# One product for input projection and convolution in the block stage of a Mamba kernel

### Which function is being tuned?

```python
def _mamba(x, in_proj_w, conv_w, conv_b, x_proj_w, dt_proj_w, dt_proj_b, A_log, D, out_proj_w):
    xz = x @ in_proj_w                            # 256 -> 2 x 512
    xi, z = jnp.split(xz, 2, axis=-1)
    xc = lax.conv_general_dilated(xi.transpose(0, 2, 1), conv_w, window_strides=(1,),
                                  padding=[(D_CONV - 1, 0)], feature_group_count=D_INNER, ...)   # 4 taps, by channel
    xc = _silu(xc + conv_b[None, :, None]).transpose(0, 2, 1)
    x_dbl = xc @ x_proj_w
    dt, Bm, Cm = jnp.split(x_dbl, [DT_RANK, DT_RANK + D_STATE], axis=-1)
    dt = jax.nn.softplus(dt @ dt_proj_w + dt_proj_b)
    A = -jnp.exp(A_log)

    def step(h, inp):
        dt_t, B_t, C_t, x_t = inp
        dA = jnp.exp(dt_t[..., None] * A)
        h = dA * h + dt_t[..., None] * B_t[:, None, :] * x_t[..., None]
        y = jnp.sum(h * C_t[:, None, :], axis=-1)
        return (h, y)
    ...
x = x + _mamba(_layer_norm(x, ln1_g, ln1_b), ...)
```

### Which lines change?

Before, `xi` was computed by 8 products and 4 products of one row (the bias of the norm times `real`) for 452 tokens, copied to SBUF by ScalarE (`pxi`), and convolved by 16 products with diagonal matrices of the taps. After, the taps are multiplied into the projection's weights once (`pconv[:, j, tap, :]`), and one sum of 8 products for each of four channel groups makes the convolution from `u`. The bias goes into ScalarE's copy of `u`, and GpSimd multiplies `u` with `real` (`pool_front`). The front has four banks of its own (`unit[2]` more), the decays have three. The places of all the front's stages are given anew.

```diff
-BEFORE_ACT = [("xhat0", -16), ("xhat1", -15), ("xhat2", -14), ("xhat3", -13), ("u", -9), ("xi0", -6), ("xi1", -5),
-              ("xi2", -3), ("xi3", -1), ("xc0", 2), ("xc1", 2), ("xc2", 2), ("xc3", 2), ("dt0", 9), ("exp0", 9),
-              ("dt1", 10), ("exp1", 10), ("ln0", 11), ("dt2", 11), ("exp2", 12), ("ln1", 12), ("ln2", 13), ("dt3", 16),
-              ("exp3", 16), ("ln3", 17)]
-BEFORE_PE = [("xT", -12), ("xi0", -9), ("xi1", -8), ("conv0", -6), ("xi2", -6), ("conv1", -5), ("xi3", -4),
-             ("conv2", -3), ("conv3", -1), ("xp", 4), ("dt0", 7), ("dt1", 7), ("dt2", 7), ("sum0", 13), ("sum1", 14),
-             ("sum2", 15), ("dt3", 15), ("sum3", 19)]
...
+BEFORE_ACT = [("xhat0", -18), ("xhat1", -17), ("xhat2", -16), ("xhat3", -15), ("u", -12), ("xc0", 4), ("xc1", 4),
+              ("xc2", 4), ("xc3", 4), ("dt0", 11), ("exp0", 11), ("dt1", 12), ("exp1", 12), ("ln0", 13), ("dt2", 13),
+              ("exp2", 14), ("ln1", 14), ("dt3", 14), ("exp3", 15), ("ln2", 15), ("ln3", 16)]
+BEFORE_POOL = [("real", -11)]
+BEFORE_PE = [("xT", -13), ("conv0", -11), ("conv1", -8), ("conv2", -5), ("conv3", -1), ("xp", 5), ("dt0", 9),
+             ("dt1", 9), ("dt2", 9), ("dt3", 9), ("sum0", 15), ("sum1", 16), ("sum2", 17), ("sum3", 18)]
...
+REPLACES = {"xT0": "dt0", "xT1": "dt1", "conv0": "dt2", "conv1": "dt3", "conv2": "xT0", "conv3": "xT1",
+            "xp": "conv0", "dt0": "conv1", "dt1": "conv2", "dt2": "conv3", "dt3": "xp"}
...
-        front_bank = [bank[0], bank[1], bank[2]]
-        pdecay = [y_ps[0], y_ps[1], unit[0], unit[2]]
+        front_bank = [unit[2], bank[0], bank[1], bank[2]]
+        pdecay = [y_ps[0], y_ps[1], unit[0]]
...
+        def pool_front(pool, name, k):
+
+            r0 = batch_and_place(k)[1]
+            pool.wait_ge(*marked("u", k))
+            if k == 0:
+                pool.wait_ge(front_in, 16 * len(load_front))
+            nc.gpsimd.tensor_tensor(pu[:, :, :], pu[:, :, :], preal[:, None, r0:r0 + BLKX].to_broadcast([P, KD, BLKX]),
+                                    ALU.mult).then_inc(b_pool, 1)
...
                 for j in range(KD):
-                    last = a_.activation(pu[:, j, :], pbank[f"xT{j}", k][:, 0:BLKX], ACT.Copy, scale=g1c[:, j:j + 1])
+                    last = a_.activation(pu[:, j, :], pbank[f"xT{j}", k][:, 0:BLKX], ACT.Identity, scale=g1c[:, j:j + 1],
+                                         bias=b1c[:, j:j + 1])
                 last.then_inc(b_act, 1)
-            elif name[:2] == "xi":
-                g = int(name[2])
-                act.wait_ge(*marked(name, k))
-                if k:
-                    act.wait_ge(*marked(f"conv{g}", k - 1))
-                a_.activation(pxi[:, g, :], pbank[name, k][:, 0:BLKX], ACT.Copy).then_inc(b_act, 1)
...
-            elif name[:2] == "xi":
-                pe.wait_ge(*marked("row", 0))
-                pe.wait_ge(*marked("u", k))
-                dst = pbank[name, k][:, 0:BLKX]
-                for j in range(KD):
-                    t.matmul(dst, w_in[:, j, g * P:(g + 1) * P], pu[:, j, :], start=(j == 0), stop=False)
-                last = t.matmul(dst, pbias[:, g * P:(g + 1) * P], preal[0:1, r0:r0 + BLKX], start=False, stop=True)
             elif name[:4] == "conv":
-                pe.wait_ge(*marked(f"xi_sb{g}", k))
+                pe.wait_ge(*marked("real", k))
                 if k == 0:
                     pe.wait_ge(small_done, SMALL)
-                for tap in range(NTAP):
-                    last = t.matmul(pbank[name, k][:, 0:BLK], pconv[:, g, tap, :],
-                                    pxi[:, g, NTAP - 1 - tap:NTAP - 1 - tap + BLK], start=(tap == 0), stop=(tap == NTAP - 1))
+                for j in range(KD):
+                    for tap in range(NTAP):
+                        last = t.matmul(pbank[name, k][:, 0:BLK], pconv[:, j, tap, g * P:(g + 1) * P],
+                                        pu[:, j, NTAP - 1 - tap:NTAP - 1 - tap + BLK],
+                                        start=(j == 0 and tap == 0), stop=(j == KD - 1 and tap == NTAP - 1))
...
         load_front = [
             (w_in[:, :, 0:DI], in_proj_w[:, 0:DI].rearrange("(k p) n -> p k n", p=P)),
-            (preal[:, :], real.to_broadcast([48, PRE + HALO])),
-            (pnear[:, :], real[:, 0:NTAP - 1].to_broadcast([P, NTAP - 1])),
+            (preal[:, :], real.to_broadcast([P, PRE + HALO])),
+            (cw_row, conv_w.rearrange("d o t -> o d t").to_broadcast([P, DI, NTAP])),
         ]
...
                 divide(0)
+                pool_front(pool, "real", 0)
                 divide(1)
...
-                for g in range(DG):
-                    for tap in range(NTAP):
-                        v.tensor_scalar(pconv[:, g, tap, :], ident[:, :], cw[:, g, tap:tap + 1], None, ALU.mult)\
-                            .then_inc(small_done, 1)
+                dve.wait_ge(front_in, 16 * len(load_front))
+                for tap in range(NTAP):
+                    v.tensor_tensor(pconv[:, :, tap, :], w_in[:, :, 0:DI], cw_row[:, None, :, tap].to_broadcast([P, KD, DI]),
+                                    ALU.mult).then_inc(small_done, 1)
```

More of the change, by code:

```diff
@@ L172 @@
[L172 to L181, removed]
@@ L184 @@
-REPLACES = {"xT0": "dt1", "xT1": "dt2", "xi0": "dt3", "xi1": "xT0", "conv0": "xT1", "xi2": "xi0", "conv1": "xi1",
-            "xi3": "xi2", "conv2": "xi3", "conv3": "conv0", "xp": "conv1", "dt0": "conv2", "dt1": "conv3",
-            "dt2": "xp", "dt3": "dt0"}
+BEFORE_ACT = [("xhat0", -18), ("xhat1", -17), ("xhat2", -16), ("xhat3", -15), ("u", -12), ("xc0", 4), ("xc1", 4),
+              ("xc2", 4), ("xc3", 4), ("dt0", 11), ("exp0", 11), ("dt1", 12), ("exp1", 12), ("ln0", 13), ("dt2", 13),
+              ("exp2", 14), ("ln1", 14), ("dt3", 14), ("exp3", 15), ("ln2", 15), ("ln3", 16)]
@@ new lines @@
+BEFORE_POOL = [("real", -11)]
+BEFORE_PE = [("xT", -13), ("conv0", -11), ("conv1", -8), ("conv2", -5), ("conv3", -1), ("xp", 5), ("dt0", 9),
+             ("dt1", 9), ("dt2", 9), ("dt3", 9), ("sum0", 15), ("sum1", 16), ("sum2", 17), ("sum3", 18)]
+BEFORE_DVE = [("xp", 8), ("relu0", 11), ("relu1", 12), ("lg0", 12), ("relu2", 13), ("lg1", 13), ("relu3", 14),
+              ("lg2", 15), ("lg3", 16), ("later0", 17), ("w0", 17), ("later1", 18), ("w1", 18), ("later2", 19),
+              ("w2", 19), ("later3", 20), ("w3", 20), ("near", -9)]
@@ L312, in program @@
         pu = psb("pu", [P, KD, BLKX])
-        pxi = psb("pxi", [P, DG, BLKX])
         pxc = psb("pxc", [P, DG, BLK])
+        psoft = psb("psoft", [P, 2, DG, BLK])
+        plog, pcor = psoft[:, 0, :, :], psoft[:, 1, :, :]
+        cw_row = psoft[:, :, :, :].rearrange("p a g t -> p (a g t)")[:, 0:DI * NTAP].rearrange("p (d t) -> p d t", t=NTAP)
+        preal = psb("preal", [P, PRE + HALO])
+        pconv = psb("pconv", [P, KD, NTAP, DI])
+        pones = psb("pones", [P, BLK])
+        pdrive, plater = [psb("pdrive0", [P, DG, BLK])], [psb("plater0", [P, DG, BLK + 1])]
         pxp_all = psb("pxp", [48, 2, BLK])
         pxp = [pxp_all[:, k, :] for k in range(2)]
[L317 to L323, removed]
         psb = lambda name, shape, dt=F32: sb(name, shape, dt, steps_mem)
@@ L457, in dve_done @@
             return sum(on_dve(r) for r in range(s + 1))
-        SMALL = 2 + DG * NTAP
+        SMALL = 2 + NTAP
         def near_done(b):
-            return small_done, SMALL + (b + 1) * KD * (NTAP - 1)
+            return small_done, SMALL + (b + 1) * (NTAP - 1)
         def steps_used(n):
@@ L479, in placed @@
             return [what for _, what in sorted(todo, key=lambda t: t[0])]
-        pe_order = [(name, k) for k in range(NBLK) for name in (FIRST_PE if k == 0 else [name for name, _ in BEFORE_PE])]
-        pe_order.insert(1, ("bias", 0))
+        pe_order = [(name, k) for k in range(NBLK) for name in
+                    [name for name, _ in BEFORE_PE]]
         PE_FIRST = pe_order.index(("xT", 1))
@@ L490, in program @@
         pe_steps = [what for _, what in pe_placed]
-        READER = {"xT0": "u", "xT1": "u", "xp": "xp_sb", **{f"xi{g}": f"xi_sb{g}" for g in range(DG)},
+        READER = {"xT0": "u", "xT1": "u", "xp": "xp_sb",
                   **{f"conv{g}": f"xc{g}" for g in range(DG)}, **{f"dt{g}": f"w{g}" for g in range(DG)}}
-        pbank, before_use = {**dict(zip((("xT0", 0), ("xT1", 0), ("xi0", 0)), front_bank)), ("dt3", 0): pdecay[NDEC - 1]}, {}
+        pbank, before_use = dict(zip(("xT0", "xT1", "conv0", "conv1"), front_bank)), {}
         for k in range(NBLK):
             for use, last_ in REPLACES.items():
[L497 to L500, removed]
+                if (last_, k) in pbank or (last_, k - 1) in pbank:
+                    before_use[use, k] = last_, k if (last_, k) in pbank else k - 1
+                    pbank[use, k] = pbank[before_use[use, k]]
+                else:
+                    pbank[use, k] = pbank[use]
         SMALL_OF = (0, 1, 4, NBLK)
@@ L506, in program @@
```

(39 more changed lines are left out.)

### What did one profiled run look like?

One profiled execution on the slowest core, in us unless ns is written; L12 is line 12 of the kernel. 1 busy time (PEld: TensorE's weight loads), 2 busy tenths in 40 slices (PEclk: granted clock), 3 DMA queues, 4 the chain that ended last, 5 costly groups with the idle time before them and its releaser, 6 DMA issues. The chain is left out here.

```text
span 1018.1 us, 8986 instructions; the slowest of 8 cores (1005.4 to 1018.1 us)
## 1 busy us (share of the span) xinstructions
PE 700.1 (69%) x1956; PEld 361.4 (35%) x1956; DVE 723.3 (71%) x1759; ACT 597.1 (59%) x1123; POOL 587.0 (58%) x399
## 2 busy tenths in 40 slices
PE   0998776877777876876876876153075687587884
PEld 0344332323322322322322322031053465465653
DVE  1989049749859959769769769976689998794121
ACT  1142167567677677577577576768474856464333
POOL 1383537648657658657667567595775775562121
PEclk9988597697797797787887887565588789798888
DMA  6881201211101112111111111111111111110000
GB/s 151 203 224 41 72 9 46 55 28 38 61 30 43 50 37 46 55 27 47 55 27 47 37 35 43 42 29 47 50 34 50 51 47 46 48 42 0 1 1 21
DMA packets 44007, 51.29 MB, mean 50 GB/s; under 512 B 10542, under 2 KB 38514, under 8 KB 43954
## 3 DMA queue, kind: packets, MB, share of 16 engines
q1 hardware_dynamic: 40210, 50.55, 18.1%
q10 hardware_dynamic: 3744, 0.18, 0.3%
HBM read 49.90 MB, written 0.82 MB: 50 GB/s over the span
## 5 line engine op out<-in xcount | busy, mean ns | idle before, releaser
L656 POOL TENSOR_TENSOR pwb<-pdrive,pbrow 128x896 f32<-128x896 f32 x192 | 396.1, 2091 | 210.9 <-DVE pwb L858 192.8
L858 DVE SCALAR_TENSOR_TENSOR pwb<-y_ps,pwb 128x448 f32<-128x448 f32 x256 | 149.1, 619 | 90.4 <-ACT y_ps L727 80.1
L858 DVE SCALAR_TENSOR_TENSOR pwb<-unit,pwb 128x448 f32<-128x448 f32 x256 | 149.2, 620 | 65.9 <-ACT unit L727 54.7
L727 ACT ACTIVATE y_ps<-plater,aneg 128x448 f32<-128x448 f32 x256 | 151.5, 623 | 38.2 <-DVE pwb L858 37.5
L727 ACT ACTIVATE unit<-plater,aneg 128x448 f32<-128x448 f32 x256 | 151.7, 624 | 31.3 <-DVE pwb L858 31.3
L763 PE MATMUL bank<-pxi,pconv 128*128 128x448 f32 x256 | 113.6, 590 | 11.4 <-ACT pxc L692 6.3
L1418 POOL TENSOR_TENSOR drive<-wx,rows 128x1024 f32<-128x1024 f32 x32 | 75.7, 2366 | 36.6 <-DVE unit L1591 31.8
L756 PE MATMUL bank<-pu,w_in 128*128 128x452 f32 x128 | 75.2, 723 | 21.3 <-ACT pu L678 21.3
L780 PE MATMUL bank<-pdrive,ident 128*128 128x448 f32 x62 | 43.2, 788 | 63.1 <-DVE pcor L827 63.1
L1591 DVE TENSOR_TENSOR_SCAN unit<-unit,drive 128x512 f32<-128x512 f32 x64 | 76.3, 1220 | 12.7 <-ACT unit L1171 9.8
L685 ACT ACTIVATE pxi<-bank 128x452 f32<-128x452 f32 x32 | 17.5, 546 | 104.6 <-PE bank L757 104.6
(11 more groups left out here) (292 smaller groups left out, 1274.9 us busy)
## 6 DMA issues: line engine op xcount, KB each, us to landing
pbrow<-before_rows SPq DMA_DIRECT2D x96, 224.0 KB, 3.2
rows<-rows_scratch SPq DMA_DIRECT2D x32, 256.0 KB, 3.4
px<-in_before_dram SPq DMA_DIRECT2D x15, 448.0 KB
w_f<-in_L_attn_ffn_w_dram SPq DMA_DIRECT2D x2, 1024.0 KB
w_l<-in_L_ffn_qweights_dram SPq DMA_DIRECT2D x1, 1536.0 KB, 10.1
lora_scale<-in_L_ffn_scales_dram SPq DMA_DIRECT2D x2, 768.0 KB, 10.7
w_in<-in_L_attn_in_proj_w_dram SPq DMA_DIRECT2D x2, 512.0 KB, 8.0
w_qkv<-attn_in_proj_weight_dram SPq DMA_DIRECT2D x1, 768.0 KB
```

The lines of the kernel that those rows point to most:

```text
L656: nc.gpsimd.tensor_tensor(dst, w, row, ALU.mult).then_inc(b_wb_pool, 1)
L727: nc.scalar.activation(pdecay[q % NDEC][:, 0:BLK], plater[k % 2][:, g, 0:BLK], ACT.Exp, scale=aneg[:, g, n:n + 1]).then_inc(b_decay, 1)
L858: v.scalar_tensor_tensor(pwb[s % NWB][:, j, :], pdecay[(2 * s + j) % NDEC][:, 0:BLK], 1.0, pwb[s % NWB][:, j, :], ALU.mult, ALU.mult, accu ...
```

### How fast was the old version?

| | us |
|---|---|
| time before, median of 3 runs | 1017.72 |
| the profiled execution: its own time / its span | 1019.88 / 1018.1 |
| VectorE (DVE) busy in the span | 723.3 (71%) |
| TensorE (PE) busy | 700.1 (69%) |
| ScalarE (ACT) busy | 597.1 (59%) |
| GpSimd (POOL) busy | 587.0 (58%) |

### What was predicted before the run?

No engine was taken as full; VectorE, waiting for ScalarE's decays and GpSimd's products, carried the sum. A net 3.5 to 4 us over seven blocks, 24 to 28 us, with set-up zero, gave 991 us, range 967 to 1,014.

### Did it help?

The kernel now needs 3.8% less time.

The kernel takes 979.66 us (median of 4 runs) where it took 1018.5 us: a ratio of 0.9618, with a 95% interval of 0.9599 to 0.9637. Each median has one slow run in it (1047.72 and 992.47 us), and the ratio leaves them out. The profiled execution took 979.68 us, its longest core 977.6 us.

The account below looks back on a forecast made before the run.

Parts of the forecast that it names:

- no engine was full: Block stage, before: of 80 us a block VectorE is busy 62, ScalarE 57, GpSimd 54, TensorE 62.
- the waits of VectorE: Block stage, before: over two blocks VectorE stands 14.5 + 10.1 us for decays, 3.4 for products, about 14 a block.
- TensorE was said to be even: TensorE in a block: 28 products become 32, and 26 to 35 us of work replace 27.
- of 12.3 us of decay waits some 6 go: VectorE in a block: about 6 of 12.3 us spent waiting for ScalarE's decays disappear.
- The waits before the four projections' copies: ScalarE in a block: 8 us of waiting for TensorE before the pxi copies goes, with four copies of 0.55 us.
- the wait at `pxc`: VectorE at ScalarE's pxc between two table loads: waits 5.86 us; about half stays, since loads and pxc stay.
- 6 less 2 to 3: VectorE in a block: some 6 us of decay waits go, 2 to 3 come back; stated net 3.5 to 4.
- seven blocks: Block stage: the net 3.5 to 4 us a block counts over seven prepared blocks, 24 to 28 us.
- GpSimd was to cost VectorE: GpSimd's added 904-column product, about 2.1 us, and its wait for u take 1 to 2 us of VectorE's time.
- A decay bank less: Decay banks: ScalarE's lead shrinks by 0.6 us at each excursion, costing about 1 us a block in all.
- The set-up: Before the blocks: block 0's shorter chain stands against a larger first load and a wait behind GpSimd's division; counted zero.
- The strongest counter-case: GpSimd stalls for u, delaying products; VectorE loses 6 to 9 us a block: about 1,040 us; slower by over 2%: 0.09.

### Why was the prediction right, and which of its terms was too small?

**The main cause.** The gain is ScalarE's waiting for TensorE. ScalarE makes the decays that VectorE multiplies, and works through one fixed list; when it stood in that list before a projection, a convolution or a step size that TensorE had not finished, no decay was made. Before, it stood so for 15.4 us a block, after for 0.05 us; VectorE's wait for decays fell from 14.4 to 4.4 us a block, and the five blocks that could gain went from 75.2 to 67.5 us each, 38.5 us of the 40.5 between the two spans. It was shown from both sides. With four copies of 0.55 us put back into the new kernel at places where ScalarE had to wait for TensorE, most blocks took 75 to 76 us again and the kernel 1041.14 us. With four copies of the same size where nothing had to be waited for, the blocks of all undisturbed cores took 67.6 us. So the waits are worth the whole gain of the blocks, and the work of copying nothing. What took the waits away is parted only in part: later places alone, on the old kernel, gave about a third of the gain (1007.01 us); the fused product and the fourth bank were not tried each by itself in an order that suits it.

**Right: no engine was full, and the waits of VectorE were the price.** The forecast was 991 us, with a range of 967 to 1,014; 979.66 us were measured. TensorE was said to be even, and it was, 56.5 and 56.0 us busy a block. The forecast read an 80 us stretch as one block; a block took 75.2 us, and no engine was full in that either.

**Too small: "of 12.3 us of decay waits some 6 go".** 10.1 us a block went, of 14.4; the stretch from which 12.3 was read had less of them than the four blocks 2 to 5. One stop of ScalarE was left out of that term: it stood 4.2 us a block for the late fourth step size and its neighbours (16.8 us in four blocks). The new order makes that step size with the others; later places alone took that stop away as well (0.2 us in four blocks). The waits before the four projections' copies were set at 8 us a block and were 8.9. Each was short (at most 2.9 us), but together they are far more than the lead that ScalarE can have over VectorE: four banks of 0.62 us, 2.5 us at best by this estimate. How much of VectorE's 10.1 us came from which of these stops is not shown. Of the wait at `pxc`, ScalarE's four activations between two table loads, half was to stay; 3.82 of 5.86 us did. The net was 7.7 us a block, forecast 3.5 to 4 (its own terms, 6 less 2 to 3, make 3 to 4).

On these two table loads, the Trainium skill, "ScalarE: Activation LUTs", section "What ACT_TABLE_LOAD costs", gives 1,283 ns for the load and about 1,380 ns for a drain. The trace has the 1.28 us; but the load starts 0.01 us behind the decay before it (279.57 behind 279.56), and the next function 0.02 us behind the load (280.87 behind 280.85), so no drain is to be seen here.

**Too many: seven blocks.** Only blocks 1 to 5 had the gain. Block 0 took the convolutions of block 1 that had stood ahead of it (+3.3 us on the slowest core), and the last two prepare no projection. Fewer blocks and a larger term made 38.5 us where 24 to 28 were forecast. The two errors work against each other (seven blocks at 7.7 us would have been 54), so that the time came out nearer to the forecast than its terms is luck.

**The prices: right in size, and one not named.** GpSimd was to cost VectorE 1 to 2 us a block, and VectorE's wait for products rose by 2.05 us. A decay bank less was to cost 1 us a block, 7 in all; taken away alone from the kernel before, it cost about 5 us (ratio 1.0051), 3 of them in the last block. Not named was VectorE's own work: it rose by 1.5 us a block, by instructions that took longer beside GpSimd's (the last section has them). The set-up was set at zero. On the slowest core the end of block 0 came 7.8 us sooner, in the median of the cores 3 us.

**The strongest counter-case came, and cost little.** The case was that GpSimd reaches its new product of `u` with `real` too early and stands still until ScalarE has made `u`. It does, 14.8 us a block. What it lost was time in which it had stood for VectorE before (24.7 us a block): it lives on a lead of eight buffers, and then makes its 51 us of products with one short pause.

**What paces a block now is not settled.** After the change TensorE is busy 56.0 us of a block's 67.5 and VectorE 59.9. TensorE's other 11.5 us are waits on the ring from `u` over GpSimd's product, the convolutions, `pxc`, the step sizes and the sums back to the transposes. In a kernel with the same blocks, two cores had a granted clock of 0.74 in place of 0.82; one of them was busy on TensorE for 63.3 and 64.2 us in its blocks 4 and 5, 7.3 and 8.2 more than in its block 3, and these blocks took 71.2 and 72.1 us, 3.6 and 4.5 more than undisturbed ones. A TensorE that set the pace alone would have shown in full, so at the undisturbed clock it seems to have some room. ScalarE has room too: 2.2 us more of its work a block were free.

### What carries over to other kernels?

Where engines work in fixed order, count what the engine that feeds the busiest one waits for, in that stage, and sum all its stops: many short ones can add up to more than the one long gap (here 8.9 us a block before the copies, none over 2.9, beside 2.3 at the convolutions). Then ask of each stop whether the work is needed by that engine at all (a fused product takes the copy and its wait away), or comes too early in its list (moving alone gave about a third here). The copy's own time was no measure of the gain: in a kernel where ScalarE stood some 16 us a block for VectorE, 2.2 us of copies without a wait cost nothing.

### What did the runs show of the hardware?

One of VectorE's steps for the softplus, `pcor` (a tensor with two scalars, SBUF to SBUF, 128x448; the trace of the kernel after has it as `psoft`), takes 0.38 us or up to 2.9 us, in the same kernel. VectorE after, in one block:

```profile
298.21 2.57 DVE L805 TENSOR_SCALAR psoft<-plater 128x448 f32<-128x448 f32 x1
...
302.38 1.99 DVE L805 TENSOR_SCALAR psoft<-plater 128x448 f32<-128x448 f32 x1
...
307.06 0.38 DVE L805 TENSOR_SCALAR psoft<-plater 128x448 f32<-128x448 f32 x1
```

GpSimd in the same stretch:

```profile
296.35 4.18 POOL L658 TENSOR_TENSOR pwb<-pdrive,pbrow 128x896 f32<-128x896 f32 x2
302.03 2.08 POOL L658 TENSOR_TENSOR pwb<-pdrive,pbrow 128x896 f32<-128x896 f32 x1 [1.50 <-DVE pwb L836]
```

The two long ones begin while a product of GpSimd runs; the first lasts through the next product too (there are two in the 4.18 us). Both end 0.25 us behind the end of GpSimd's (300.78 behind 300.53, 304.37 behind 304.11); the short one has GpSimd idle. The Trainium skill, "SBUF — State Buffer", section "Who interferes with whom", has the two engines share a pair of ports under an exclusive lock; the trace agrees.

In blocks 2 to 5 of both kernels two of the four in each block are long: 1.4 to 1.5 us before, 2.0 to 2.9 us after, when they begin earlier in GpSimd's product or last through a second one. Their mean went from 0.93 to 1.35 us, 1.65 us a block in all, which is about what VectorE's busy time rose by. TensorE's sums wait for them, 9.8 us in these four blocks after.
